# Where the second graph layer's columns are put into the order token, batch: in the relu's store, or in the product's read

### What is the reference?

```python
def graph_part(x, adj, Wg0, bg0, Wg1, bg1, ...):   # x: 64 batches, 128 tokens, 128 features
    h = relu(einsum('ts,bsh->bth', adj, x @ Wg0 + bg0))
    h = relu(einsum('ts,bsh->bth', adj, h @ Wg1 + bg1))      # the second graph layer
    for p in range(1, 5):        # LSTM over windows of p tokens, all batches and windows at once
        ...

def reference(x, adj, ...):
    x = layernorm(x + masked_attention(x, W, adj))           # 4 heads
    return layernorm(x + graph_part(x, adj, ...))
```

### Which lines change?

`second_layer_h` reads `y2` through a view in the order token, batch: consecutive columns are 128 elements (512 bytes) apart. Its result in PSUM, the bias add and `h2a` are then in that order too; the bias is repeated over the four batches inside each token, and the relu reads and writes plain rows of 512.

```diff
 def second_layer_h(g, m, to):
     pe.wait_ge(y2_ready, g + 1)
-    nc.tensor.matmul(to, wg1[:], y2[:, m % 2, :], start=True, stop=True).then_inc(h2_mm, 1)
+    nc.tensor.matmul(to, wg1[:], y2[:, m % 2, :].rearrange("p (b t) -> p t b", b=GB), start=True, stop=True).then_inc(h2_mm, 1)

 def relu_of_h2(g, m):
     act.wait_ge(h2_added, g + 1)
-    nc.scalar.activation(h2_cols[:, cols(g)].rearrange("p (t b) -> p b t", b=GB),
-                         h2a[:, m % 2, :].rearrange("p (b t) -> p b t", b=GB), ACT.Relu).then_inc(h2_ready, 1)
+    nc.scalar.activation(h2_cols[:, cols(g)], h2a[:, m % 2, :], ACT.Relu).then_inc(h2_ready, 1)

 def add_h2_bias(g, m, of):
     dve.wait_ge(h2_mm, g + 1)
     need(dve, h2_ready, g - 1)
-    nc.vector.tensor_tensor(h2a[:, m % 2, :].rearrange("p (b t) -> p b t", b=GB),
-                            of.rearrange("p (b t) -> p b t", b=GB),
-                            bias1[:].unsqueeze(1).to_broadcast([D, GB, D]),
+    nc.vector.tensor_tensor(h2a[:, m % 2, :].rearrange("p (t b) -> p t b", b=GB),
+                            of.rearrange("p (t b) -> p t b", b=GB),
+                            bias1[:].unsqueeze(2).to_broadcast([D, D, GB]),
                             ALU.add).then_inc(h2_added, 1)
```

### What does the profiler show before the change?

One profiled execution on the slowest core, in us unless ns is written; L12 is line 12 of the kernel. 1 busy time (PEld: TensorE's weight loads), 2 busy tenths in 40 slices (PEclk: granted clock), 3 DMA queues, 4 the chain that ended last, 5 costly groups with the idle time before them and its releaser, 6 DMA issues.

```text
span 496.9 us, 10729 instructions
## 1 busy us (share of the span) xinstructions
PE 459.7 (93%) x3629; PEld 382.2 (77%) x3644; DVE 413.2 (83%) x1014; ACT 377.8 (76%) x764; POOL 121.6 (24%) x167
## 2 busy tenths in 40 slices
PE   6788999999999988977999999999999999999971
PEld 3566887888888776636899778998779987799961
DVE  2989999999999996554787898887998879988874
ACT  1466788888888887863777788878898777987764
POOL 1654544444444233110000133000230001320004
PEclk9899999999999999997999999999999999999995
DMA  5502321121111111100000001000101001010012
GB/s 154 170 23 66 106 66 65 65 65 65 63 63 63 44 44 65 42 1 0 2 0 2 1 1 42 2 2 1 42 3 42 1 2 42 2 44 1 2 43 84
DMA packets 10702, 19.81 MB, mean 40 GB/s; under 512 B 1568, under 2 KB 2464, under 8 KB 10656
## 3 DMA queue, kind: packets, MB, share of 16 engines
q1 hardware_dynamic: 8352, 15.03, 9.2%
q10 hardware_dynamic: 2304, 4.20, 2.2%
HBM read 10.83 MB, written 4.19 MB: 30 GB/s over the span
## 4 chain that ended last, share of the span: by engine, by line
PE 71%; ACT 11%; DVE 11%; issue 5%; DMA 1%; POOL 0%; ACTq 0%; DVEq 0%; SPq 0%; POOLq 0%
PE psum L1016 24%; PE psum L1018 17%; PE psum L1027 6%; PE psum L289 3%; DVE sc L640 3%; PE psum L349 3%; PE psum L356 3%; PE psum L307 3%; ACT pr L467 3%; PE psum L333 2%; ACT pt L473 2%; PE psum L283 2%; PE psum L325 2%; ACT h1a L497 2%; DVE mx L634 1%
## 5 line engine op out<-in xcount | busy, mean ns | idle before, releaser
L929 ACT ACTIVATE k_or_gates<-psum,b_lstm 128x256 f32<-128x256 f32 (+2 forms) x312 | 159.1, 562 | 37.3 <-PE psum L1018 24.4
L1016 PE MATMUL psum<-h_split,w_hi 128*128 128x256 f32 (+2 forms) x576 | 148.7, 320 | 1.9 <-DVE h_split L982 1.8
L1016 PEld LDWEIGHTS psum<-h_split,w_hi 128*128 128x128 f32 x576 | 102.8, 190 | 11.1 <-DVE h_split L982 2.3
L1018 PE MATMUL psum<-h_step_split,w_hi 128*128 128x256 f32 (+2 forms) x384 | 102.1, 328 | 4.7 <-DVE h_step_split L982 4.5
L1016 PE MATMUL psum<-h_split,w_lo 128*128 128x256 f32 (+2 forms) x288 | 87.6, 308 | 0.0
L1018 PEld LDWEIGHTS psum<-h_step_split,w_hi 128*128 128x128 f32 x384 | 67.2, 190 | 11.9 <-DVE h_step_split L982 5.9
L937 ACT ACTIVATE tanh_c<-cell 128x512 f32<-128x512 f32 (+2 forms) x88 | 45.0, 511 | 22.6 <-DVE cell L956 12.7
L1018 PE MATMUL psum<-h_step_split,w_lo 128*128 128x256 f32 (+2 forms) x192 | 59.5, 314 | 0.0
L1016 PEld LDWEIGHTS psum<-h_split,w_lo 128*128 128x128 f32 x288 | 54.9, 191 | 3.6 <-issue 2.4
L1587 POOL TENSOR_TENSOR h_split<-h_all,h_split 128x512 fp32r<-128x512 f32 x8 | 12.1, 1510 | 171.0 <-DVE h_split L982 171.0
L467 ACT ACTIVATE pr<-sc 128x512 f32<-128x512 f32 x64 | 38.8, 640 | 18.2 <-DVE sc L640 18.2
(11 more groups left out here) (92 smaller groups left out, 839.4 us busy)
## 6 DMA issues: line engine op xcount, KB each, us to landing
xt<-x_cols SPq DMA_DIRECT2D x16, 256.0 KB, 2.9
xr<-x_rows SPq DMA_DIRECT2D x16, 256.0 KB, 2.8
x_rows<-x ACTq DMA_DIRECT2D x16, 256.0 KB, 3.2
out<-out_sb SPq DMA_DIRECT2D x7, 512.0 KB, 2.6
w_raw<-w_ih SPq DMA_DIRECT2D x3, 256.0 KB, 3.4
w_raw<-w_hh SPq DMA_DIRECT2D x3, 256.0 KB, 3.8
out<-out_sb SPq DMA_DIRECT2D x2, 256.0 KB, 2.0
w_in<-w_ih SPq DMA_DIRECT2D x1, 256.0 KB, 4.4
```

What stands on the lines that cost most here:

```text
L929: nc.scalar.activation(gates[c][:, GATE[gate], 0:n], psum[:, BANK[c][GATE[gate]], 0:n], ACT.Tanh if gate == "G" else ACT.Sigmoid, bias=b_l ...
L1016: return nc.tensor.matmul(shaped(bank, slot)[:, batches], weights, h_view(h_split[c][:, x_part], slot)[:, batches], **flags)
L1018: return nc.tensor.matmul(bank, weights, h_step_split[c][:, x_part, 0:width(slot)], **flags)
```

### What were the times without the change?

| what | value |
|---|---|
| median of 3 runs | 499.01 us (498.69 to 499.07) |
| the profiled execution | 498.54 us; span 496.9 us, mean granted TensorE clock 0.979 |
| busy over the span | TensorE 93%, VectorE 83%, ScalarE 76%, GpSimd 24% |
| chain that ended last, by engine | TensorE 71%, ScalarE 11%, VectorE 11%, issue 5% |
| in the stretch 140 to 170 us of the loop (30 us) | TensorE 29.60 us, VectorE 28.53 us, ScalarE 24.66 us busy |
| `second_layer_h` (L356) | 16 products, each in 2 passes; median record of a pass 592 ns |
| `add_h2_bias` (L702) | 16 x 681 ns |
| scores minus their maximum (L640), on VectorE | 64 x 681 ns |

### What happened to the run time?

New time over old: 1.0198, so slower.

The changed kernel takes 509.12 us (508.35 to 509.86, 4 runs) against 499.04 us of the kernel before in the same runs: a ratio of 1.0198, with a 95% interval of 1.0172 to 1.0224. It is slower by 10.1 us. The profiled execution has a span of 506.8 us (496.9 before), at a mean granted TensorE clock of 0.98 (0.979 before).

The account below looks back on a forecast made before the run. The prediction took TensorE as the loop's limit, busy 29.60 of 30 us, and the last relu as the drain's chain. With the scattered read hidden, 499.0 - 0.5 = 498.5 us, range 497.5 to 505.0.

Parts of the forecast that it names:

- the price of the scattered read: In TensorE's product: a scattered column takes about 0.8 ns, which the slow passes hide, so nothing is added.
- The rival of the prediction: On TensorE's path: scattered read halves the passes' rate, 0.86 us more, 16 times, about 512 us; slower had chance 0.30.
- The relu over plain rows: On ScalarE: relu falls from 1.12 to 0.64 us, some 0.48 us, 16 times, worth nothing in the loop.
- the end of the drain: Last relu, directly into the gate that starts the second phase: 0.48 us come off the chain.
- The bias add with its operand repeated along the inner dimension: On VectorE: the add should stay at 0.68 us.
- 0.4 ns more a column and pass: On TensorE's product: the weight load's extra as price, 0.4 us a product, about 505 us; slower had chance 0.30.

### Why was the prediction wrong?

**What failed: the price of the scattered read.** The forecast of 498.5 us put at nothing what TensorE pays for reading its moving operand one element every 512 bytes: the product's slow fp32 passes would hide it. Measured, a pass of the product went from 592 to 1051 ns, and on the chain of the drain a pair of passes from 0.86 to 1.74 us, which is 1.74 / 2 / 512 = 1.70 ns a column and pass, where it was 0.84.

The term came from another operand and another instruction: the records of two groups of weight loads, 192 ns with one element every 32 bytes and 140 ns with plain rows, were read as a doubling from 0.4 to 0.8 ns a column. The doubling was a supposition about rows that show only a difference, and the rows do not even show that the step made the difference. In the same kernel the weight loads of another product, over plain rows, have a record of 192 ns too, and the loads in steps of 32 bytes followed one another every 0.11 us, like the plain ones. With the product's own read in steps of 32 bytes, a pair of passes took 1.83 us on the chain of the drain: (1.83 - 0.86) / 2 / 512 = 0.95 ns more a column and pass, not 0.4.

**The main cause of the 10.1 us: each column of the product's moving operand comes alone, with no second one from the same 16 bytes behind it, which doubles the product's time on TensorE's path.** With the plain read put back and all else left as changed, the kernel took 498.92 us. With one column from each 16 bytes a pass took 1051 ns (512 bytes apart) or 1097 ns (32 bytes apart); with two it took 605 ns (neighbours) or 612 ns (8 bytes apart); with four, 592 ns, as for plain rows. So neither the distance between places nor the number of dimensions counts, but whether a place gives a second column at once. How large a place is stays open: pieces of 16 and of 32 bytes fit all these reads, and so does a second column at most 8 bytes away; a read in steps of 16 bytes was not run. The Trainium skill, SBUF — State Buffer, section "Door 1: The DMA port swizzle", states that consecutive accesses to one 16-byte line go at full bandwidth, with two or more hits in a line needed to hide the access; these passes agree, at 605 and 612 ns with two hits and 1051 and 1097 ns with one.

**The rival of the prediction: its price for one product was right, its sum too high.** The other outcome that it named was a read that halves the rate: each product costs 0.86 us more, 16 times, on TensorE's path, about 512 us. One product costs 0.87 us more in the loop (1.92 against 1.05). But ten turns grew by 7.27 us, 0.73 each: in the kernel before, TensorE's weight loads for the values of the attention waited 0.29 us a turn for the bias add to free their bank, and behind the longer product this wait is gone from the trace; that work's stretch of the chain fell from 1.03 to 0.91 us. In the drain, six products grew the time by 2.84 us and not by 5.2; there the chain before ran for long stretches through ScalarE and VectorE, and part of the added time falls beside them, which is read from the two chains and was not tested by itself. With the relu's 0.5 us off, 9.9 us of span are left. With the plain read and the product issued twice, the same 0.86 us more a turn without any scattered read gave turns of 12.41 us (12.42 in the changed kernel) and, in one run, +9.5 us: nothing else shows in the loss.

**What was right.** The relu over plain rows takes 619 ns instead of 1120, and in the loop this is worth nothing: with the plain read put back a turn stayed at 11.69 us, and ScalarE's wait for TensorE, ahead of the copy of the first layer's product, grew by the same 0.5 us a turn. At the end of the drain 0.49 us did come off the chain (1.12 to 0.63 us in the last relu). The bias add with its operand repeated along the inner dimension took 681 ns, as before.

**The range.** The forecast range ended at 505 us, at 0.4 ns more a column and pass, a price that no run shows for this read, and so left out the case of the halved rate, for which the prediction had the right size for one product. An unmeasured price on the path of an engine that is busy 29.60 of 30 us deserved the whole of that case inside the range.

### What carries over to other kernels?

A reordering has to be paid by the engine that has room: here 0.5 us a group on ScalarE, which idled 1.5 us a turn, were exchanged for 0.87 us on TensorE, which had no room. Before a matmul reads its moving fp32 operand through a rearranged view, count how many columns in a row come from the same 16 bytes: in this product a pass took 1.8 times as long by its record with one, 1.02 to 1.03 times with two, and no longer with four. And before a difference between two rows is taken as a price, look for other rows of the same instruction: here plain weight loads had the long record as well, and the pace of the loads in a row showed no price. Carried to another operand, such a difference belongs into the range, not into the sum.

### What did the runs show of the hardware that was not expected?

The moving operand's scattered read was dearer than the stationary one's at the same step of 32 bytes: the product took 1.79 ns a column and pass (1.83 us / 2 / 512), while weight loads of 128 columns followed one another every 0.11 us, at most 0.9 ns a column. Their record of 192 ns, against 140 ns for the plain rows of the other transposes, did not show in that pace. And the step of 32 bytes was a little slower than that of 512: 1097 against 1051 ns by the record, 1.83 against 1.74 us for a pair of passes on the chain; the cause was not looked for.
